# One tile masked a phase earlier, the products with S one tile later, and the last normalization by tile on ScalarE and GpSimd

**Profile.** One profiled execution on the slowest core, in us unless ns is written; L12 is line 12 of the kernel. 1 busy time (PEld: TensorE's weight loads), 2 busy tenths in 40 slices (PEclk: granted clock), 3 DMA queues, 4 the chain that ended last, 5 costly groups with the idle time before them and its releaser, 6 DMA issues.

```text
span 1007.4 us, 14065 instructions
## 1 busy us (share of the span) xinstructions
PE 832.9 (83%) x4326; PEld 696.9 (69%) x4326; DVE 773.8 (77%) x1978; ACT 533.0 (53%) x668; POOL 527.3 (52%) x1427
## 2 busy tenths in 40 slices
PE   0887999999999989899795689889799986779980
PEld 0776887787778778689684567767577765657760
DVE  6668898999899977044748589888899869768677
ACT  3365666666666653257674365646565754622110
POOL 3025455645664551157877087866668782834010
PEclk9987999999999999889997799989899998989995
DMA  5048676667666660000004222222111312222302
GB/s 175 1 146 272 190 217 210 220 199 214 212 213 204 173 188 1 1 1 1 1 2 167 84 83 85 84 85 84 49 49 72 102 67 84 84 86 82 96 1 84
DMA packets 25274, 110.04 MB, mean 109 GB/s; under 512 B 2912, under 2 KB 10848, under 8 KB 19040
## 3 DMA queue, kind: packets, MB, share of 16 engines
q1 hardware_dynamic: 22880, 92.23, 25.3%
q0 software_dynamic: 2304, 16.78, 8.6%
HBM read 73.35 MB, written 35.65 MB: 108 GB/s over the span
## 4 chain that ended last, share of the span: by engine, by line
PE 41%; DVE 24%; issue 15%; POOL 10%; ACT 5%; DVEq 1%; POOLq 0%; ACTq 0%
PE ms L752 11%; DVE cand L1211 5%; PE acc L706 4%; DVE win L1200 4%; PE trp L739 3%; DVE top L1225 2%; DVE cand L1230 2%; POOL hi L284 2%; PE lg L672 2%; PE acc L707 2%; PE trp L697 2%; PE lg L673 2%; PE lg L602 2%; ACT junk L944 1%; DVE e L1316 1%
## 5 line engine op out<-in xcount | busy, mean ns | idle before, releaser
L964 ACT COPY pt<-trp 128x512 f32<-128x512 f32 x128 | 72.3, 589 | 283.5 <-PE trp L739 164.1
L944 ACT ACTIVATE junk<-e,tr 128x2048 fp8e4<-128x2048 f32 x64 | 128.3, 2004 | 18.0 <-POOL tr L293 16.3
L952 ACT ACTIVATE junk<-e,tr 128x2048 fp8e4<-128x2048 f32 x64 | 128.5, 2008 | 2.9
L752 PE MATMUL ms<-xa,pt 128*128 128x256 f32 x512 | 125.5, 395 | 4.8 <-ACT pt L964 4.8
L752 PE MATMUL ms<-hy,pt 128*128 128x256 f32 x512 | 115.9, 379 | 0.8 <-ACT pt L964 0.8
L752 PEld LDWEIGHTS ms<-xa,pt 128*128 128x128 f32 x512 | 97.6, 198 | 20.7 <-issue 8.5
L1211 DVE MAX8 cand<-win 128x8 f32<-128x128 f32 x512 | 105.3, 280 | 2.2
L752 PEld LDWEIGHTS ms<-hy,pt 128*128 128x128 f32 x512 | 94.8, 190 | 13.4 <-issue 1.2
L1200 DVE SCALAR_TENSOR_TENSOR win<-e,tr 128x1024 f32<-128x1024 f32 x64 | 82.5, 1289 | 19.7 <-POOL tr L293 18.1
L739 PE MATMUL trp<-ident,e 128*128 128x128 f32 x512 | 72.0, 280 | 29.0 <-DVE p_inv L1338 29.0
L706 PE MATMUL acc<-h_split,st_hi 128*128 128x512 f32 x256 | 95.3, 411 | 0.0
(11 more groups left out here) (190 smaller groups left out, 2120.9 us busy)
## 6 DMA issues: line engine op xcount, KB each, us to landing
s_rows<-in_adj_dram SPq DMA_DIRECT2D x16, 1024.0 KB, 8.4
st_store<-st_hi SPq DMA_DIRECT2D x32, 512.0 KB, 3.1
st_store<-st_lo SPq DMA_DIRECT2D x32, 512.0 KB, 4.0
colacc<-in_adj_dram POOLq DMA_DIRECT2D x16, 1024.0 KB, 11.0
st_even<-st_store SPq DMA_DIRECT2D x8, 2048.0 KB, 7.8
st_odd<-st_store SPq DMA_DIRECT2D x8, 2048.0 KB, 8.1
x_in<-in_x_dram SPq DMA_DIRECT2D x2, 1024.0 KB, 7.1
x_again<-in_x_dram SPq DMA_DIRECT2D x1, 2048.0 KB, 16.5
```

Source lines behind the costliest of these rows:

```text
L752: last = nc.tensor.matmul(ms[:, 0:D], pt[:, j % 2, b, :], rhs[:, i, :], start=(i == 0), stop=(i == NT - 1))
L944: nc.scalar.activation(junk[:, :], e[:, k, :], ACT.Relu, bias=tr[:, k, 0:1], scale=-1.0, accum_out=gs[:, k, 0:1], saturate=False).then_inc ...
L952: nc.scalar.activation(junk[:, :], e[:, k, :], ACT.Sign, bias=tr[:, k, 0:1], scale=-1.0, accum_out=gs[:, k, 1:2], saturate=False).then_inc ...
```

**Timings so far.**

- time, median of 3 (lowest, highest): 1010.76 us (1010.36, 1012.33)
- the profiled execution: time, span: 1009.34 us, 1007.4 us
- busy: PE, DVE, ACT, POOL: 832.9, 773.8, 533.0, 527.3 us
- share of the chain that ended last: PE, DVE, POOL, ACT, issue: 41, 24, 10, 5, 15 %

**Reference program.**

```python
h = jnp.maximum(_layernorm(x), 0.0)
# step s of 2:
Q, K = Xa @ W1, Xa @ W3
logits = Q @ W2 @ K.T
# keep in each row the largest entries up to a softmax mass of 0.9, then softmax
A = nucleus_softmax(logits, 0.9)
Xf = Rf @ Xf          # Rf, Rb: S = adj + I, scaled by row and by column sums
Xb = Rb @ Xb
Xa = A @ Xa
Z = Z + (Xf @ U1[s] + Xb @ U2[s] + Xa @ U3[s])
# after both steps
Y = X + Z
out = x + (Y - mu) / sqrt(var + eps) * gamma + beta
```

**Modification.**

- Mask of tile 0 of step 1 (with its flags) goes into the projection rounds; its place there is `FLAG_ROUND` = 11. The maxima, logits, exponentials and evaluations of the first tiles are placed anew among the rounds; tile 5's maximum, logits and (just behind the rounds) exponentials come earlier too.
- In the loop, PE does the S products of tile a - 1 where it did those of tile a; iteration 0 has none and the last has two tiles' worth. DVE adds them after `add_z`.
- Flag rows of the tiles behind 0 go into bank `trp[0]` instead of `ms`, so turning flags waits for a copy of ACT and no longer for `add_z`.
- ACT's evaluations are ordered anew in an iteration (second and third evaluation first, the first evaluation of the newest tile at the end).
- The last norm: per tile, ACT sums, ACT squares and sums, POOL makes the scale, ACT normalizes, POOL multiplies by gamma, adds beta and adds x. The POOL part (`finish`) comes four tiles at a time in the last four iterations of POOL's loop. DVE has no part in it.
- The transposed Xa and Y of step 0 lie in the room of `v_split` instead of that of `e`, so the exponentials of tiles 3 and 4 no longer wait for it; `x_again` is loaded ahead of the last five loads of S.
- One POOL instruction fewer in each threshold move.

```diff
-LN_ROWS = ((0, 8), (8, 16), (0, 8), (8, 12), (12, 16))
+LN_ROWS = ((0, 8), (8, 16))
+OUT_ROWS = ((0, 4), (4, 8), (8, 12), (12, 15), (15, 16))
+FLAG_ROUND = 11
...
-        y1 = at("y1", [P, NT, D], F32, o + 12 * 4096)
+        y1_parts = [at("y1_a", [P, 8, D], F32, o + 8 * 4096), at("y1_b", [P, 4, D], F32, o + 13 * 4096),
+                    at("y1_c", [P, 2, D], F32, o + 14 * 4096), at("y1_d", [P, 2, D], F32, o + 15 * 4096)]
+        xt_parts = [at("xt_a", [P, 4, D], F32, o + 12 * 4096), at("xt_b", [P, 8, D], F32, o + 10 * 4096),
+                    at("xt_c", [P, 2, D], F32, o + 14 * 4096 + 2048), at("xt_d", [P, 2, D], F32, o + 15 * 4096 + 2048)]
...
-        xt = at("xt", [P, NT, D], F32, o + 3 * 8192)
-        x_again = at("x_again", [P, NT, D], F32, o + 8192)
...
-            for u in range(NT):
+            for u in range(NT - 5):
                 load_st(u)
             sp.wait_ge(lg_full, 2 * NT)
             sp.dma_start(gb[:, 0, :], gamma.partition_broadcast(P)).then_inc(gb_loaded, 16)
             sp.dma_start(gb[:, 1, :], beta.partition_broadcast(P)).then_inc(gb_loaded, 16)
-            sp.wait_ge(pt_full, 4 * (NT + 13))
             sp.dma_start(x_again[:, :, :], x.rearrange("(t p) d -> p t d", p=P)).then_inc(x_again_loaded, 16)
-            final_blocks = LN_ROWS[2:]
-            for n, (first, last) in enumerate(final_blocks):
-                sp.wait_ge(y_final, n + 1)
+            for u in range(NT - 5, NT):
+                load_st(u)
+            for first, last in OUT_ROWS:
+                sp.wait_ge(y_final, last)
                 sp.dma_start(out[first * P:last * P, :].rearrange("(t p) d -> p t d", p=P),
                              hy[:, first:last, :]).then_inc(stored, 16)
-            sp.wait_ge(stored, 16 * len(final_blocks))
+            sp.wait_ge(stored, 16 * len(OUT_ROWS))
 
...
+            def set_mean(a):
+                pool.wait_ge(y_summed, a + 1)
+                pool.tensor_scalar(mean[:, a:a + 1], y_sum[:, a:a + 1], -1.0 / D, None, ALU.mult).then_inc(mean_set, 1)
+
+            def set_scale(a):
+
+                col = slice(a, a + 1)
+                pool.wait_ge(y_squared, a + 1)
+                seq.settle()
+                seq.step(pool.tensor_scalar(sq_sum[:, col], sq_sum[:, col], 1.0 / D, LN_EPS, ALU.mult, ALU.add))
+                seq.step(pool.tensor_tensor(rstd[:, col], sq_sum[:, col], power[:, 0:1], ALU.pow))
+                pool.tensor_tensor(sq_sum[:, col], mean[:, col], rstd[:, col], ALU.mult).then_inc(scale_set, 1)
+
+            def finish(a):
+                y = hy[:, a, :]
+                pool.wait_ge(y_normed, a + 1)
+                pool.wait_ge(gb_loaded, 32)
+                pool.wait_ge(x_again_loaded, 16)
+                seq.step(pool.tensor_tensor(y, y, gb[:, 0, :], ALU.mult))
+                seq.step(pool.tensor_tensor(y, y, gb[:, 1, :], ALU.add))
+                pool.tensor_tensor(y, y, x_again[:, a, :], ALU.add).then_inc(y_final, 1)
+
             scale_y(0)
...
-            seq.step(eng.tensor_tensor(col(15), col(14), col(12), ALU.mult))
-            return eng.tensor_tensor(t, col(15), lo[:, k, 0:1], ALU.add)
+            return eng.tensor_scalar(t, col(14), col(12), lo[:, k, 0:1], ALU.mult, ALU.add)
...
-            for n in range(5, NT + 3):
+            for n in range(5, NT + 7):
                 if live(n - 1):
                     bracket_guess(0, n - 1)
                 if live(n - 2):
                     bracket_guess(2, n - 2)
+                if live(n - 7):
+                    set_mean(n - 7)
                 if live(n):
                     grow(1, n)
+                if live(n - 1):
+                    bracket_guess(1, n - 1)
                 if live(n - 3):
                     judge(1, n - 3)
                 if live(n):
                     first_guess(1, n)
-                if live(n - 1):
-                    bracket_guess(1, n - 1)
-            inverse_root(2)
-            inverse_root(3)
-            inverse_root(4)
+                if live(n - 7):
+                    set_scale(n - 7)
+                if n >= NT + 3:
+                    for a in range(4 * (n - NT - 3), 4 * (n - NT - 3) + 4):
+                        finish(a)
 
         @block.tensor
         def _(pe):
...
+                if t == FLAG_ROUND:
+                    pe.wait_ge(flag_read, NT + 1)
...
-                wait(pe, z_read if s else xa_done, a)
-                if s and a == 0:
-                    pe.wait_ge(v_done, NT)
-                nc.tensor.matmul(ms[0:1, D:D + P], flag[:, a % NK:a % NK + 1], ident[:, :],
+                if s and a:
+                    row = trp[0][0:1, 0:P]
+                    pe.wait_ge(y_lo_set, NT)
+                    pe.wait_ge(pt_copied, 4 * (ga - 1) - 1 if a > 1 else 4 * NT)
+                else:
+                    row = ms[0:1, D:D + P]
+                    if s:
+                        pe.wait_ge(v_done, FLAG_ROUND)
+                    else:
+                        wait(pe, xa_done, a)
+                nc.tensor.matmul(row, flag[:, a % NK:a % NK + 1], ident[:, :],
...
-            v_rounds(0, 2)
-            logits(1, 1)
-            v_rounds(2, 4)
+            v_rounds(0, 1)
             logits(1, 2)
-            v_rounds(4, 7)
+            v_rounds(1, 5)
             logits(1, 3)
-            v_rounds(7, 10)
+            v_rounds(5, 8)
             logits(1, 4)
-            v_rounds(10, NT)
+            v_rounds(8, 14)
             logits(1, 5)
+            v_rounds(14, NT)
+            turn_flags(1, 1)
             for n in range(4, NT + 4):
                 a = n - 4
-                turn_flags(1, a)
-                sv_products(a, 0)
-                sv_products(a, 1)
+                if a > 1:
+                    turn_flags(1, a)
+                if a:
+                    sv_products(a - 1, 0)
+                    sv_products(a - 1, 1)
+                if a == NT - 1:
+                    sv_products(a, 0)
+                    sv_products(a, 1)
                 p_transposes(1, a, 0, None)
                 p_transposes(1, a, 1, None)
...
-                elif s and u >= 3:
-                    act.wait_ge(z_made, NT // 2 * (u - 2))
...
+            def sum_rows(a):
+                act.wait_ge(acc_read, NT + a + 1)
+                wait(act, y_summed, a)
+                nc.scalar.activation(y_junk[:, 0, :], hy[:, a, :], ACT.Copy, accum_out=y_sum[:, a:a + 1], saturate=False).then_inc(y_summed, 1)
+
+            def sum_squares(a):
+                act.wait_ge(mean_set, a + 1)
+                wait(act, y_squared, a)
+                nc.scalar.activation(y_junk[:, 1, :], hy[:, a, :], ACT.Square, bias=mean[:, a:a + 1],
+                                     accum_out=sq_sum[:, a:a + 1], saturate=False).then_inc(y_squared, 1)
+
+            def normalize(a):
+                act.wait_ge(scale_set, a + 1)
+                nc.scalar.activation(hy[:, a, :], hy[:, a, :], ACT.Identity, bias=sq_sum[:, a:a + 1],
+                                     scale=rstd[:, a:a + 1]).then_inc(y_normed, 1)
+
...
-            for n in range(4, NT + 4):
+            for n in range(5, NT + 9):
                 a = n - 4
-                if n > 4:
-                    if live(n - 1):
-                        evaluate(0, n - 1)
-                    if live(n - 2):
-                        evaluate(2, n - 2)
-                    if live(n):
-                        exponentials(1, n)
-                    if live(n - 1):
-                        relu_sum(1, 1, n - 1)
...
+                if live(n - 2):
+                    evaluate(2, n - 2)
+                if live(n - 1):
+                    evaluate(1, n - 1)
+                if live(n - 7):
+                    sum_squares(n - 7)
+                if live(a):
+                    copy_pt(NT + a, 0)
+                    copy_pt(NT + a, 1)
+                if live(n - 9):
+                    normalize(n - 9)
+                if n > 5 and live(n):
+                    exponentials(1, n)
+                if live(a):
+                    copy_pt(NT + a, 2)
+                    copy_pt(NT + a, 3)
+                if live(n):
+                    evaluate(0, n)
+                if live(n - 6):
+                    sum_rows(n - 6)
...
-                dve.wait_ge(acc_read, NT + a + 1)
+                dve.wait_ge(z_added, NT)
...
+            row_maximum(1, 0)
             split_y(0)
-            row_maximum(1, 0)
-            v_rounds(0, 2)
             row_maximum(1, 1)
-            v_rounds(2, 4)
+            v_rounds(0, 1)
             row_maximum(1, 2)
-            v_rounds(4, 8)
+            v_rounds(1, 6)
             row_maximum(1, 3)
-            v_rounds(8, 10)
+            v_rounds(6, 8)
             search(1, 0)
-            v_rounds(10, 13)
+            v_rounds(8, 9)
             row_maximum(1, 4)
-            v_rounds(13, 15)
+            v_rounds(9, FLAG_ROUND)
+            read_flags(1, 0)
+            v_rounds(FLAG_ROUND, 13)
+            mask(1, 0)
```

(170 more changed lines are left out.)

24 lines of the change are left out of this document (11 added, 13 removed).

**Effect.** New time over old: 1.0054, so slower.

The kernel after takes 1016.68 us (median of 20 runs, 1013.73 to 1021.1), the kernel before 1011.35 us (20 runs, 1008.3 to 1015.54). The ratio is 1.0054, 95% interval 1.0041 to 1.0067: the change makes the kernel 0.5% slower. The profiled execution has a span of 1014.2 us, before 1007.4 us: 6.8 us more.

The account below looks back on a forecast made before the run. PE and DVE were taken to hold each other in turns where the change acts. Terms 18 + 6 - 11 - 6 gave 7 us less, plus 1 for ACT's order: 1003 us, 8 times in 10 between 985 and 1016.

Parts of the forecast that it names:

- The start: Around the projection rounds: two waits, about 22 us, go; the added mask and maximum lengthen the rounds by 4 us; net 18 us gained.
- The last iteration: At the end: one tile's S products, 11.2 us, move into the last iteration behind DVE's last search; 11 us lost.
- The tail: After the last transposes: 36 POOL operations at 0.75 us plus three scale chains, 35 us against 29.4 before; 6 us lost.
- The loop: PE's 34.4 us wait for DVE's add goes, most returning as waits for the mask: 6 us gained, ACT's order 1 more.
- The rival named: In the tail: POOL's 36 operations take 1.2 us each, adding 16 us, to 1019 us; slower by over 0.2% had chance 0.23.

**Why the prediction was wrong.**

The forecast was 1003 us, faster; measured were 1016.68 us, slower. It had four terms.

- **The start. Near in size, not by the way it named.** It said that masking tile 0 and making tile 5's logits in the projection rounds takes two waits away, 22 us, and lengthens the rounds by 4: 18 us gained. PE turned the flags of tile 2 16.1 us earlier (604.0 to 587.9), and both waits went (10.9 and 10.8 us). But in the rounds PE's wait for DVE's low half of Y grew from 4.5 to 22.5 us, 18 more where the forecast had 4; the longest, 10.7 us, fell while DVE did the search of tile 1 and ACT an evaluation of tile 2, both placed ahead of the last two rounds. PE's idle time up to that event fell by 3.3 us only (91.2 to 87.9). The other 12.8 us are work that PE no longer does there, nearly all of it the products with S of one tile (11.2 us) that stand in the last iteration now. That the size came near is luck.
- **The last iteration.** It said that S products one tile later put one tile's 11.2 us behind DVE's last search: 11 us lost. PE's last iteration went from 20.7 to 33.0 us, 12.3 lost. Right. It is the same work that left the start: the two stretches together gained 3.8 us, where the forecast had 7.
- **The tail.** It said that 36 operations of POOL at 0.75 us and three scale chains of 2 us stand behind the last transposes, 35 us in all and 6 us lost. They took 0.722 us each and began 0.76 us apart on average, the chains took 2.0 us, and from the last transposes to POOL's last operation it was 35.2 us (976.9 to 1012.1). The stretch behind PE's last product grew by 4.0 us. Right. That the order of ACT's instructions makes it, and not POOL's speed, was not seen: with ACT's statistics of tiles 12 to 14 ahead of the last tile's copies, 36 of the same operations ran beside PE and the stretch was 15.6 us.
- **The loop. This step failed.** The forecast said that PE's wait for DVE's add, 34.4 us, goes and that most of it comes back as waits for the mask: 6 us gained, 1 more by ACT's new order. The loop got 6.6 us longer (353.5 to 360.1), 13.6 us away from that. This is nearly the whole miss: the misses of the other three terms, 1.9, 1.3 and -2.0 us, about cancel (these are differences of the two profiled spans, 6.8 us apart, where the medians are 5.3 apart). Two things were missed. First, the wait did not come back at the mask (20.0 us before, 19.9 with the last norm back on DVE) but at ACT's copies and POOL's flags: with the last norm as before and all else of the change kept, PE waited 18.9 us for the copies and 11.7 us for the flags, 30.6 in all, where it had waited 33.7 and 4.1 us for the add and the copies, and the loop was 3.4 us shorter than before. Second, the norm by tile was counted in the tail alone, but its statistics run in the loop, on ACT and POOL, which hand each other the thresholds. They made the loop 10.0 us longer (350.1 to 360.1). Of that, 5.8 us are ACT's squares standing ahead of the copies and waiting for POOL's mean, as moving them behind the copies showed (354.3). The other 2.5 to 4.2 us are about what the work itself costs, by the loops without the statistics (351.8) and with the norm on DVE (350.1); each of these lengths is that of one profiled execution.

The rival named was POOL's operations at 1.2 us. They kept to 0.72 us; the time it gave, 1019 us, came near for another reason.

The main cause of the measured outcome: the last norm by tile on ACT and POOL costs 14.0 us (1016.68 against 1002.68 us with the norm back on DVE), and that turns a schedule that is 0.8% faster than the kernel before (ratio 0.9919) into one that is 0.5% slower. The cost lies in where its steps stand in ACT's program: with the same instructions in another order on ACT alone the kernel took 994.12 us, 22.6 us less than the kernel after and 8.6 us less than with the norm on DVE. The schedule itself gives little because most of the 16.1 us at the start are products put off, for which the last iteration pays 12.3 us.

Open: how much each of ACT's new order of evaluations, the other bank for flags and the later products does to the loop by itself was not tried apart. Nor were the search of tile 1 and the evaluation of tile 2 moved behind the last rounds, so what PE's wait of 10.7 us there costs in the end is not shown.

**What to carry to other kernels.**

Work that is free by an engine's busy share is not free by its place in the program: where an instruction that waits for another engine stands ahead of one that a third engine waits for, both waits add up, so cost such a step by what stands behind it. In the last iterations, check for every postponed step which long wait it stands behind; here a row ready 38 us earlier had its sum put behind a wait for PE of 25.7 us, and 36 operations that could have run beside PE came after it. Work moved one iteration later to fill a gap at the start comes back at the end (12.3 us for products of 11.2), so before you count a gain at an event, check that the same work lies ahead of it in both kernels: by the busy time of the engine, only 3.3 of the 16.1 us gained here were idle time.

**What the runs showed of the hardware.**

**PE's waits also cost afterwards here.** In the iteration around 690 us of the kernel after, PE works up to 689 us at the full granted clock (2.4 GHz), waits 3.8 us for the copy, and then has the lower one (0.50, 1.2 GHz) for 4.2 us:

```profile
677.00:689.00 12.00, 12.00 (x57) 9.83 (x56) 11.49 (x16) 9.87 (x12) 9.53 (x27) 1.00 0.00 0
689.00:692.80 3.80, 0.04 (x1) 0.01 (x1) 2.82 (x10) 1.19 (x4) 3.26 (x7) 0.84 0.95 328
692.80:697.00 4.20, 4.17 (x11) 3.38 (x12) 4.03 (x17) 2.82 (x4) 3.72 (x10) 0.50 0.47 203
```

The first eight products took 3.75 us there, against 1.97 us for the eight at 698.0 in the kernel before, where the clock was 1.00. Over the loop, from the flags of tile 2 to those of tile 15, PE is busy 307.0 us after (clock 0.91), and 302.1 us with the norm on DVE (clock 0.94), for the same 1347 instructions: 4.9 of the 10.0 us between them are slower work and not waiting.

**POOL is held by DVE instructions with two operands in SBUF.** One threshold operation on 128x1, median 0.377 us, took 2.48 us at 685.06 while DVE did its mask product of 2.35 us from 684.94; the mean, median 0.238 us, took 1.32 us at 690.21 beside DVE's window product of 1.28 us from 690.15. The DVE instructions:

```profile
684.94 2.35 DVE L1392 SCALAR_TENSOR_TENSOR e<-e,t_star 128x2048 f32<-128x2048 f32 x1
690.15 1.28 DVE L1255 SCALAR_TENSOR_TENSOR win<-e,tr 128x1024 f32<-128x1024 f32 x1 [0.95 <-POOL tr L310]
```

Both held operations stood in the chain that ACT and PE waited for. The Trainium skill, SBUF — State Buffer, section "Who interferes with whom", says that a DVE instruction with two SBUF inputs contends with a GpSimd instruction that reads SBUF, and calls the shared ports an exclusive lock. The trace agrees: each held operation ends within 0.3 us of the end of the DVE instruction beside it.

**POOL's price by size.** A two-input operation of 128x128 took 0.447 us at its shortest (line 390 of the kernel before), one of 128x256 took 0.722 us (line 531 after, lowest and median): 2.15 ns for each further element. The Trainium skill, GPSIMD Engine Reference, section "3.1 Elementwise — side-by-side cycle accounting", gives about 2.6 cycles per element for a two-input operation at 1.2 GHz, which makes an estimate of 2.17 ns. The trace agrees.
